# A Perceiver block on one core: self-attention's filler, the projection's banks and unread products moved or added

## What was changed

The filler of the attention steps is dealt out anew: the first pair has items in its third step as well, the queries are complete two steps earlier, and the output projection starts one step earlier. The first scores no longer wait for query chunk 1; the first turning of probabilities does. The output projection's half tiles 2 to 7 use banks 6, 7, 4, 5, 6, 7 in place of 6 and 7 in turn, a half tile waits for an addition one further back, and the turnings of the normalised tiles stand inside half tiles 4, 5 and 7. VectorE takes the low parts of these tiles one or more half tiles later. Ahead of self-attention TensorE makes 18 f16 products, and 7 more after the first tile is turned, which nothing reads; at the start of the program it makes six such products in f32, once the first tile of x has landed.

```diff
--- before.py
+++ after.py
@@ -352,7 +352,7 @@
         SA_STEPS = PAIRS * TT
         SA_LAG = 2
         SA_OUT, SA_Q = 4, 5
-        SA_FILL = 4 * [(6, 7, 0, 11)] + [(5, 5, 0, 6), (4, 4, 0, 8), (5, 5, 0, 6)]
+        SA_FILL = [(4, 5, 5, 10)] + 3 * [(6, 7, 0, 11)] + [(6, 6, 0, 6), (6, 5, 0, 7), (6, 6)]
 
         def q_filling(k):
 
@@ -361,7 +361,7 @@
 
         def proj_bank(k):
 
-            return (SA_Q, 0)[k] if k < 2 else WORK + k % 2
+            return (SA_Q, 0, WORK, WORK + 1, SA_OUT, SA_Q, WORK, WORK + 1)[k]
 
         def hidden_bank(j):
 
@@ -647,8 +647,8 @@
                     dve.wait_ge(proj_added, k + 1)
                     ln_tile(t, 2, x1, norm_b, FRONT_LN3)
                 f_check(k)
-                if t >= 1 and h == 0:
-                    ln_low(t - 1, 2, xb_hl, FRONT_LN3)
+                if k in (3, 5, 6):
+                    ln_low({3: 0, 5: 1, 6: 2}[k], 2, xb_hl, FRONT_LN3)
             ln_low(TT - 1, 2, xb_hl, FRONT_LN3)
             for j in range(HT):
                 hid_value(j, short)
@@ -672,7 +672,15 @@
                 outputs(long)
 
         def self_attention_and_ffn_pe(pe, transpose_tokens, split_product):
+            def unread_products(count):
+
+                for k in range(count):
+                    nc.tensor.matmul(ps[:, WORK, :], ident16[:, :], wqkv[0][0][:, 0, 0:512], start=True, stop=True)
+
+            pe.wait_ge(w_split, W_SA + DC)
+            unread_products(18)
             transpose_tokens(0, FRONT_LN2, norm_b, 1)
+            unread_products(7)
             def projection_item(n, i, bank):
 
                 k, c = divmod(n, DC)
@@ -714,7 +722,7 @@
                 i, t = divmod(k, TT)
                 if k < SA_STEPS:
                     if t == 0:
-                        pe.wait_ge(work_out, SA_FIRST + max(i - 1, 0))
+                        pe.wait_ge(work_out, SA_FIRST + i - 1)
                     at_least(pe, sa_exp, 2 * (k - 1))
                     for j in range(2):
                         rows = slice(64 * j, 64 * j + 64)
@@ -734,6 +742,8 @@
                 m = k - SA_LAG
                 if 0 <= m < SA_STEPS:
                     at_least(pe, sa_turned_out, 2 * m)
+                    if m == 0:
+                        pe.wait_ge(work_out, SA_FIRST)
                     for j in range(2):
                         pe.wait_ge(sa_norm, 2 * m + j + 1)
                         for c in range(m % TT + 1):
@@ -745,16 +755,18 @@
                     if part == 0:
                         pe.wait_ge(work_out, SA_FIRST + n)
                     projection_item(SA_FIRST + n, part, SA_Q)
-                if k == SA_STEPS - TT:
+                if k == SA_STEPS - TT - 1:
                     pe.wait_ge(w_split, len(w_jobs))
                     pe.wait_ge(sa_out_split, PAIRS - 3)
                     pe.wait_ge(work_out, SA_FIRST + PAIRS - 2)
                     proj_items(0, 0, 6)
+                if k == SA_STEPS - TT:
+                    proj_items(0, 6, 9)
                 if k == SA_STEPS - TT + 1:
-                    proj_items(0, 6, 12)
+                    proj_items(0, 9, 14)
                 if k == SA_STEPS - 1:
                     pe.wait_ge(sa_out_split, PAIRS - 2)
-                    proj_items(0, 12, 18)
+                    proj_items(0, 14, 18)
                 if k == SA_STEPS:
                     pe.wait_ge(sa_exp, 2 * SA_STEPS - 2)
                     proj_items(1, 0, 12)
@@ -769,13 +781,14 @@
                 proj_items(k, 21, 24)
             for k in range(3, 2 * TT):
                 t, h = divmod(k, 2)
-                if k >= 4:
-                    pe.wait_ge(proj_added, k - 1)
-                proj_items(k, 0, 3 * DC)
-                if k == 3:
-                    transpose_tokens(0, FRONT_LN3, norm_b, 2)
-                elif t >= 2 and h == 0:
-                    transpose_tokens(t - 1, FRONT_LN3, norm_b, 2)
+                if k >= 5:
+                    pe.wait_ge(proj_added, k - 3)
+                turned = {4: (0, 12), 5: (1, 18), 7: (2, 10)}.get(k)
+                cut = turned[1] if turned else 3 * DC
+                proj_items(k, 0, cut)
+                if turned:
+                    transpose_tokens(turned[0], FRONT_LN3, norm_b, 2)
+                    proj_items(k, cut, 3 * DC)
 
             def gate_up_product(j, m, way, c0, c1):
 
@@ -790,6 +803,7 @@
 
             pe.wait_ge(front_free, FRONT_LN3 + 2 * (TT - 1))
             pe.wait_ge(short.hi, f_no["gate", 1] + 1)
+            pe.wait_ge(proj_added, 2 * TT - 2)
             for m in range(2):
                 gate_up_product(0, m, short, 0, N - P)
             transpose_tokens(TT - 1, FRONT_LN3, norm_b, 2)
@@ -1459,6 +1473,9 @@
                     last.then_inc(qt_ready, 1)
 
             pe.wait_ge(ident_ready, 10)
+            pe.wait_ge(x_loaded[0], 16)
+            for k in range(6):
+                nc.tensor.matmul(ps[:, WORK, :], ident[:, :], x_a[:, 0, 0:512], start=True, stop=True)
             transpose_tokens(0, FRONT_LN1, norm_a, 0)
             transpose_tokens(1, FRONT_LN1, norm_a, 0)
             q_tile(0, 0, DC)
```

## What the kernel has to compute

```python
x = x + xattn(layernorm(x), ctx)       # x 512x1024, ctx 8192x1024, 32 heads of 32,
                                       # q and k RMS-normed per head, softmax over 8192
# causal self-attention, 16 heads of 64
q, k, v = split(layernorm(x) @ Wqkv.T, 3)
w = softmax(where(causal, q @ k.T / 8, -inf))
x = x + (w @ v) @ Wproj.T
# FFN with integer weights, hidden width 2816
h = layernorm(x)
x = x + down(silu(gate(h)) * up(h))
```

## The kernel as it stood

| | |
|---|---|
| device time, median of 3 | 2890.63 us (2887.25 to 2890.64) |
| profiled execution, its span | 2884.7 us, 2882.8 us |
| TensorE busy, mean granted clock | 2842.1 us (99%), 0.998 |
| VectorE busy, ScalarE busy | 2030.8 us (70%), 1831.9 us (64%) |
| chain that ended last | TensorE 97%, VectorE 2%, ScalarE 1% |
| granted clock, 2390 to 2400 us and 2400 to 2405 us | 0.80 and 0.71 |
| TensorE idle, end of cross-attention to the first value product (2392 to 2400 us) | 4.22 + 1.50 = 5.7 us |
| TensorE idle, attention steps (2497 to 2598 us) | 0.69 + 1.62 + 1.80 + 0.45 = 4.6 us |
| TensorE idle, output projection (2606 to 2652 us) | 0.71 + 0.63 + 2.24 + 0.28 + 0.26 = 4.1 us |

### One profiled run, no edit

How to read it: one execution, slowest core, us unless ns; L and a number is a source line. 1 busy time by engine, 2 the same in 40 slices (tenths; PEclk the granted TensorE clock), 3 DMA queues, 4 the chain that set the end, 5 groups by cost and what they waited for, 6 DMA issues and landing times.

```text
span 2882.8 us, 56825 instructions
## 1 busy us (share of the span) xinstructions
PE 2842.1 (99%) x22865; PEld 1375.7 (48%) x22865; DVE 2030.8 (70%) x2470; ACT 1831.9 (64%) x3012; POOL 27.8 (1%) x38
## 2 busy tenths in 40 slices
PE   8999999999999999999999999999999998999999
PEld 4544444444444444444444444444444434444444
DVE  8677777777777777777777777777777787366541
ACT  5676666666666666677666666666666674363640
POOL 0000000000000000000000000000000000000110
PEclk9999999999999999999999999999999999999999
DMA  4200000000000000112000000000000003202740
GB/s 177 101 30 30 29 29 29 29 29 29 29 29 29 29 29 30 45 60 73 29 29 29 29 29 29 29 29 29 29 29 29 30 1 113 85 1 79 240 134 31
DMA packets 29563, 139.19 MB, mean 48 GB/s; under 512 B 3488, under 2 KB 3488, under 8 KB 21280
## 3 DMA queue, kind: packets, MB, share of 16 engines
q1 hardware_dynamic: 29472, 137.92, 13.8%
HBM read 135.81 MB, written 2.10 MB: 48 GB/s over the span
## 4 chain that ended last, share of the span: by engine, by line
PE 97%; DVE 2%; ACT 1%; issue 0%; DMA 0%; ACTq 0%; DVEq 0%
PE ps L1350 61%; PE ps L1411 16%; PE ps L1509 14%; PE ps L1445 1%; PE ps L1379 1%; PE ps L1387 1%; PE ps L721 1%; PE ps L740 1%; PE ps L730 1%; ACT arena L1057 0%; PE ps L1342 0%; PE ps L1423 0%; DVE bn L1115 0%; DVE arena L1123 0%; DVE arena L644 0%
## 5 line engine op out<-in xcount | busy, mean ns | idle before, releaser
L1350 PE MATMUL ps<-arena 128*128 128x256 f16 (+1 forms) x11088 | 1822.1, 320 | 3.3 <-DVE arena L1129 1.5
L1057 ACT ACTIVATE arena<-ps,arena 128x512 f32<-128x512 f32 x2048 | 1239.4, 689 | 644.2 <-PE ps L1509 633.7
L1350 PEld LDWEIGHTS ps<-arena 128*128 128x128 f16 x11088 | 1046.7, 98 | 839.9 <-issue 266.0
L1319 DVE TENSOR_TENSOR arena<-arena 128x2048 f32<-128x2048 f32 x504 | 1152.7, 2287 | 323.8 <-ACT arena L1057 323.4
L1411 PE MATMUL ps<-arena 128*32 128x512 f32 x4096 | 493.9, 598 | 4.1 <-DVE arena L1263 3.7
L1509 PE MATMUL ps<-arena 32*128 32x512 f16 x6144 | 429.6, 377 | 2.1 <-ACT arena L1057 1.6
L1247 DVE TENSOR_TENSOR arena<-ps,arena 128x512 f32<-128x512 f32 x248 | 171.4, 691 | 126.6 <-PE ps L1411 126.6
L1411 PEld LDWEIGHTS ps<-arena 128*32 128x32 f32 x4096 | 106.6, 109 | 264.5 <-issue 260.1
L1509 PEld LDWEIGHTS ps<-arena 32*128 32x128 f16 x6144 | 115.7, 92 | 234.5 <-issue 94.0
L1109 DVE SCALAR_TENSOR_TENSOR arena<-arena 128x1024 f16<-128x1024 f32 x128 | 155.7, 1218 | 7.2 <-ACT arena L923 7.2
L923 ACT ACTIVATE arena<-arena 128x1024 f16<-128x1024 f32 x128 | 137.6, 1078 | 0.0
(11 more groups left out here) (96 smaller groups left out, 839.2 us busy)
## 6 DMA issues: line engine op xcount, KB each, us to landing
arena<-in_ctx_t SPq DMA_DIRECT2D x64, 1024.0 KB, 4.8
arena<-in_wqkv_t SPq DMA_DIRECT2D x24, 512.0 KB, 3.9
arena<-in_wg_t SPq DMA_DIRECT2D x22, 512.0 KB, 3.5
arena<-in_wu_t SPq DMA_DIRECT2D x22, 512.0 KB, 4.5
arena<-in_wd_t SPq DMA_DIRECT2D x22, 512.0 KB, 4.8
arena<-in_wkv_t SPq DMA_DIRECT2D x16, 512.0 KB, 12.2
arena<-in_wq_t SPq DMA_DIRECT2D x8, 512.0 KB, 9.6
arena<-in_wproj_t SPq DMA_DIRECT2D x8, 512.0 KB, 3.5
```

What stands on the lines that cost most here:

```text
L1057: nc.scalar.activation(probs_of(s, u)[:, j], ps[:, SCORES + j, :], ACT.Exp, scale=rs_key[b][:, t, head:head + 1]).then_inc(probs_ready, 1)
L1319: ins = nc.vector.tensor_tensor(acc, acc, p_flat, ALU.add)
L1350: return nc.tensor.matmul(dst, left[a](d), right[b_](d), start=(i == 0), stop=last_item)
```

## On the chip

Change in run time: -0.45%.

The changed kernel took 2875.23 us, the median of five executions (2874.69 to 2875.57); the kernel before 2887.41 us, the median of five as well (2886.26 to 2890.64). The ratio is 0.9955, 95% interval 0.9941 to 0.9968: 12.2 us by the medians, 9 to 17 us by the interval.

The account below looks back on a forecast made before the run. TensorE, 97% of the chain that ended last, was taken to set the time; 2.4 (pause) + 2.6 (attention) + 3.5 (projection) + 0.5 (start) = 9.0 us won, giving 2881.6 us, range 2877.5 to 2887 us.

Parts of the forecast that it names:

- The pause: Ahead of self-attention: unread products keep TensorE's clock up for the turnings and 24 products behind; 2.4 us won, idle time stays.
- The attention steps: Self-attention steps: same work, but rearranged filler removes TensorE's waits; 2.6 of 4.6 us idle won, after giving back 1 us.
- The output projection: Output projection: more banks and later turnings end TensorE's waits for a bank and normalised tiles; about 3.5 of 4.1 us idle goes.
- The start: Program start: six unread f32 products before the first turnings speed up sixteen turnings that take 3.65 us; 0.5 us won.
- The way to a slower time: Start and filler: six f32 products run to about 16 us and filler leaves equally long waits; about 2893 us, slower 0.05.

## Review

### Why the prediction was wrong, and in what it was right

**The main cause of the 12.2 us is two things: about 7.2 us of waits removed by moving work, and about 5.0 us of low clock that no longer occurs.** The kernel before with all its waits kept, but the pause ahead of self-attention and the three longest other waits of TensorE filled with unread products, took 2882.47 us: 5.0 us less than the 2887.44 us of the kernel before beside it, and 7.2 us more than the changed kernel's 2875.23. (The start of the program, where TensorE first waits 11 us, was left as it is.) The split is of medians in two comparisons; the 5.0 us are 2.0 to 7.2 us by the interval. The traces of before and after agree with the 7.2: apart from the clock behind the pause, the stages that were rearranged are 7.4 us shorter (0.76 at the first scores, 1.98 in the attention steps, 4.70 in the projection).

**The step that failed: the price of the clock was read from one profiled execution, as if the clock fell once.** The prediction charged it to the pause ahead of self-attention alone, 2.4 us, and gave the three shorter waits (1.62 and 1.80 us in the attention steps, 2.24 us in the output projection) only their idle time. In the profiled execution the clock was 1.00 behind these three. In others it wasn't: with unread products in the pause as the only change, the profiled execution shows 0.79, 0.66 and 0.66 behind the same three waits, and loses 1.6 to 1.7 us at each beyond the wait itself. The same 1.79 us wait was followed by six products in 2.52 us in that execution (granted clock 0.66) and in 1.46 us (clock 1.00) in one of the kernel before with the projection's part of the change alone. The Trainium skill, page "TensorE: Matmul & The Clock Gate", section "What's actually happening", says that the clock gate is set by how busy TensorE "has been recently", and that the point of the transition varies. The traces of this case agree in that the clock fell behind these waits, and not every time. What decides it in a given execution stays open.

**The sign of it was in the times before.** The profiled execution had taken 2884.7 us, the median of the timed ones 2890.63. The prediction took its prices from the first and subtracted them from the second. In 44 further executions the kernel before falls into groups: 12 at 2884.5 to 2884.9 us, 10 at 2886.2 to 2886.8, 12 at 2887.4 to 2887.9 and 10 at 2889.7 to 2890.5, with mean clocks from 0.998 down to 0.996. The profile came from the fastest group, and the prediction's base, a median of three, happened to be a time of the slowest. From 2884.7 us the 9.0 us of the sum lead to 2875.7, near the measured 2875.23; from 2890.63 they lead to 2881.6, which is 6.4 us too high. With its four places filled the kernel before takes 2882.47 us, so an execution of 2890.63 holds about 8.2 us of low clock, an estimate, where the prediction counted 2.4. That is 5.8 of the 6.4 us; the rest is the projection, 1.2 us more than predicted, less what the start did not give.

**The pause** (unread products keep the clock up behind it, 2.4 us predicted): right for the execution that was profiled. The traces of before and after differ by 2.24 us there. With 25 unread products in the pause as the only change, the executions at clock 1.000 lie at 2882.2 us, 2.4 below the fastest group of before. Leaving these products out of the changed kernel cost 3.5 us by the medians, 1.8 to 3.8 by single executions, since the low clock can last longer than in that profile.

**The attention steps** (filler moved into the waits, 2.6 us): right. The traces of before and after give 2.74 us, and with the filler moved alone the five fastest executions lie at about 2882.0 us, 2.7 below the fastest group of before. One us was to be given back by the last pair, which has 12 items of filler in place of 18; the wait near its end grew by 0.42 us, and a new one of 0.27 us came in the first pair.

**The output projection** (more banks and later turnings take 3.5 us of 4.1 idle): the mechanism right, the term too small. All waits that the profile shows there went, and the stretch shrank by 4.7 us, from 47.6 to 42.9, alone as well as with the rest. The waits shown (4.1 us) understate a stop: rows of an unbroken stream overlap by about 0.17 us, and four of the five stops had lost that too. By the code a half tile now waits for an addition two further back, not one as the description of the change says. Of the waits 0.63 us was for a bank; the other four, 3.5 us, were for a normalised tile. The Trainium skill, page "Perfetto Trace Analysis", section "Matmul Optimizations", asks to make use of all PSUM banks. Here that can account for the 0.63 us; no run changed the banks without the turnings.

**The start** (six unread f32 products ahead of the first turnings, 0.5 us): too high. Without them the changed kernel took 2874.92 us, no more than with them; the traces show 0.2 us by the last block of query products. They hold TensorE until 11.5 us, past the 10.8 us at which the first tile could be turned, and TensorE then waits twice 0.70 us for VectorE's splits.

**The way to a slower time**, that the first products run on to 16 us and the filler leaves new waits, did not come. They ended by 11.7 us, as their pace doubled on the way: their weight loads stand 0.86 us apart up to 8.0 us and 0.43 us from 8.5 us on. That this is the clock is read from the pace; the profile's granted clock reads 1.00 there throughout. The new filler left no wait above 0.87 us in the attention steps.

### What to carry to other kernels

Compare the profiled execution's own time with the timed ones before using its prices: where it is below them all, it shows a good execution, and what the others lose is in no row of it. When executions of one kernel fall into groups, look at their mean clocks, and treat every wait of TensorE of the same order as a place where the clock may fall; a wait then costs itself, the broken overlap (about 0.17 us here), and in some executions slow work behind it (1.6 to 1.7 us here). To price the clock apart from the wait, fill the wait with unread products and move nothing.

### What the runs showed of the hardware that was not expected

Waits of TensorE of only 1.6 to 2.2 us were followed by the low clock in some executions and not in others, at 1.6 to 1.7 us each, while behind the 4.22 us pause it was low in every trace that had the pause unfilled (24 products in 6.69 to 7.81 us in four traces, 5.34 at full clock). With these four places filled, eleven executions of a 2.9 ms kernel agreed within 0.6 us. The granted clock of the profile did not show every slow stretch: at the start of the program it reads 1.00, while sixteen turnings take 3.65 us that take 1.91 at full speed.
